# Linear attention and a routed expert layer on one core: features issued in pairs, rounds in groups, six feature banks, weights split on GpSimd

## The chip, the core and the metric

One NeuronCore of a Trainium2 chip runs the whole program. The metric is the device time of one execution in microseconds; a time here is the median of several runs, and a profile is one execution recorded by the hardware. Its engines work from queues of their own, in order, and meet only at semaphores: TensorE (PE, with its weight loads as PEld), VectorE (DVE), ScalarE (ACT), GpSimd (POOL) and SyncE (SP), which here issues the transfers.

## What is computed

Eight sequences of 256 tokens of width 128 go through one pre-norm block. First linear attention with 16 heads of width 8 and 128 features a head, then eight experts with hidden width 512, of which the two likeliest of a token count. Cut to what matters:

```python
q_p = elu(einsum('bhnd,hdf->bhnf', q, proj)) + 1.0
k_p = elu(einsum('bhnd,hdf->bhnf', k, proj)) + 1.0
kv = einsum('bhnf,bhnd->bhfd', k_p, v)
attn = einsum('bhnf,bhfd->bhnd', q_p, kv)
z = 1.0 / (einsum('bhnf,bhf->bhn', q_p, k_p.sum(axis=2)) + 1e-08)
x = x + (attn * z) @ W_out.T + b_out            # q, k, v from layernorm(x)
h = gelu(einsum('te,ieh->tih', layernorm(x), w1) + b1)
x = x + sum_i weights[t, i] * (einsum('tih,ihe->tie', h, w2) + b2)
```

## The kernel before

The work has three stages. In the first, four chunks of 512 tokens are normalized, transposed and multiplied by the weights of q, k and v; q and k are split into a high and a low half (`qk_hi`, `qk_lo`), and the projection weights too (lines 706 and 494). SyncE then stacks high, low and high rows into `stack` by transfers of 64 KB, twelve a batch (line 285), so that one product gives a feature at nearly full precision.

The second stage is the attention, a loop over the 8 sequences, called batches (`batches`, lines 231 to 237: batches 0 and 1 written out, 2 to 7 in a hardware loop with two bodies). Each engine runs the same list of 16 units u. Unit u on TensorE is one feature, `feature` (line 853): for u below 8 a 512-column product that gives key features of one half of the tokens for four heads, from 8 on two 256-column products that give query features. It goes to bank u mod 4 of `feat_ps` (`RING = 4`). ScalarE takes its exponential to `exps` (line 733), VectorE makes min(exp, 1) max the feature of it in `feats` (line 540, eight slots, `FR = 8`). Before it issues a feature TensorE waits for `feat_done`, so it is at most four features ahead of line 540.

Between the features TensorE puts the other work of the loop, at places fixed by the unit number in `body` (line 911):

- `kv_round` (line 866), eight a batch, K0 to K7: four 128x32 products side by side, one for each of four heads. One round stands behind each of units 4 to 11.
- `attn_round` (line 875), four a batch, A0 to A3, of the same form with 256 columns. A0 stands at the end of its batch behind unit 15, A1 to A3 behind units 2, 3 and 4 of the next batch.
- full-width transposes and one product: `atok_of` (behind unit 7), `xn2T_of` (9), `attnT_of` (11), the kv transposes (13), `y_of` (14). Apart from the kv transposes they serve the batch before, or the one before that.

The other engines have their shares at units of their own. ScalarE (line 729) copies the sums from PSUM: `atT` (5), `xn2T` (10), `kvT` (11), `attnT` (12), `kv_z` (13); behind units 2 and 3 it also casts the two high halves of an expert's weights, `w_hi` (line 745). VectorE (line 533) computes the denominators `den`, `rden` and `attn` (units 6, 7, 8), the sum `x1` (15) and the statistics of the second norm (0 and 1 of the batch after next). GpSimd (line 380) spreads v into `v_z`, applies the second norm (lines 397 to 405) and subtracts the low half of an expert's weights, `w_lo` (line 416), 1024 elements in each of 128 partitions. In batch 0 it also adds the output bias to x (line 410). SyncE (line 301) waits for the features of the batch before the last, stacks a batch, waits for `wlo_done` and loads one more expert into `w_raw`.

Behind the loop come the router's logits for 12 of 16 token tiles (line 960), A1 to A3 of the last batch, and the third stage: four groups of 512 tokens through eight experts (lines 970 to 1055), with the remaining router work in the first group. The eight PSUM banks are four of `feat_ps` and one each of `kv_ps`, `at_ps`, `mix_ps` and `x_ps`.

Of the kernel before, what the change touches and what calls it, by code (L numbers as in the profile page):

```python
# [20 lines left out]
F32 = mybir.dt.float32  # L21
# [6 lines left out]
P = 128  # L28
# [9 lines left out]
RING = 4  # L38
FR = 8
# [15 lines left out]
def build(nc, x, wqkvT, proj3, woT, bout, wr, wcat, b1, b2, ident, expert_no, gates_dram, out):  # L55
    with ExitStack() as ctx:
# [42 lines left out]
        xnT = exps[:, 0:2, :]  # L99
# [21 lines left out]
        gate_T = sb("gate_T", [E, 2, GT])  # L121
        res = sb("res", [P, TG, D])
# [92 lines left out]
        dve_met = sem("dve_met")  # L215
        pool_met = sem("pool_met")
# [5 lines left out]
        logits_at = ((0, T - TG, kv_ps), (T - TG, T, at_ps))  # L222
# [5 lines left out]

        def batches(eng, body):

            body(0, 0, 0, True, False, False)
            body(1, 1, 0, True, True, False)
            with eng.Fori(0, B // 2 - 1) as i:
                body(i * 2 + 2, 0, i + 1, True, True, True)
                body(i * 2 + 3, 1, i + 1, True, True, True)

        GATES_AT = {2: 0, 18: 1, 22: 2, 28: 3}

        def xnT_bank(c):
            return x_ps if c % 2 == 0 else kv_ps

        def gate_bank(q):

            return kv_ps if q == 0 else at_ps
# [16 lines left out]
        def _(sp):  # L265
# [32 lines left out]
            wcat_v = wcat.rearrange("(i k) p w n -> i k p w n", k=2)  # L298
            hi_k = qk_hi[:].bitcast(F32).rearrange("p s (i k n) -> p s i k n", n=N, k=2)
            lo_k = qk_lo[:].bitcast(F32).rearrange("p s (i k n) -> p s i k n", n=N, k=2)  # L300
            with sp.Fori(1, B // 2) as i:
                for k in range(2):

                    sp.wait_ge(feat_mm, i * (2 * U) + (k - 1) * U)
                    sp.sem_inc(sp_met)

                    sp.wait_ge(hi_done, i + 1)
                    sp.sem_inc(sp_met)
                    sp.wait_ge(lo_done, i + 1)
                    sp.sem_inc(sp_met)  # L310
                    stack_batch(i, k, hi_k[:, :, i, k, :], lo_k[:, :, i, k, :])

                    sp.wait_ge(wlo_done, i * 2 + (k - 1))
                    sp.sem_inc(sp_met)
                    sp.dma_start(w_raw[:, k, :, :], wcat_v[i, k]).then_inc(w_in[k], 16)
# [140 lines left out]
        def _(dve):  # L456
# [76 lines left out]
            def body(b, k, r, units, tail, norm):  # L533
                for u in range(U):
# [8 lines left out]
                    if norm and u == 0:  # L543
                        l2_stats_of(b - 2, k)
# [553 lines left out]
```

## Time and profile before

| | us |
|---|---|
| median of 3 runs | 341.41 |
| the three runs | 337.46, 341.41, 348.14 |
| span of the profiled execution | 335.4 |
| its own time | not listed; the span plus what lies around it |
| TensorE busy | 318.4 (95%) |
| VectorE busy | 275.7 (82%) |
| ScalarE busy | 227.4 (68%) |
| GpSimd busy | 110.0 (33%) |

The span runs from the first to the last recorded instruction; a run's time holds what lies around it too. Shares of busy time are means over three stages with different limits, so they are read stage by stage below. Products are pipelined and their recorded ends are modelled: a busy TensorE is not one at its peak, and the distance between two starts says more than a duration. The same holds on VectorE and ScalarE, where one instruction begins before the recorded end of the last.

### The profile page before, as it was taken

The numbers are of one execution on the slowest core, as the hardware profiler recorded it, in microseconds if no ns is written. First come the engines' busy times: TensorE is split into PE (matmuls) and PEld (weight loads), VectorE is DVE, ScalarE is ACT, GpSimd is POOL, SyncE is SP. The second block draws the span as 40 slices with busy tenths as digits, with TensorE's granted clock in tenths as the row PEclk, the third lists the DMA queues.
The fourth block names the chain that finished last, engine by engine and source line by source line (L and its number), as shares of the span: only waits on it lengthen the run. The fifth ranks groups of instructions, "written<-read, shape, count | busy, mean of one in ns | idle before, by whom it ended". The sixth has DMA issues, their size and how long they took to land.

```text
span 335.4 us, 6772 instructions
## 1 busy us (share of the span) xinstructions
PE 318.4 (95%) x1994; PEld 220.8 (66%) x1994; DVE 275.7 (82%) x547; ACT 227.4 (68%) x409; POOL 110.0 (33%) x117
## 2 busy tenths in 40 slices
PE   5987999999999999999899999999999999999995
PEld 2543455554655657677677777777777777787774
DVE  4798989998999897669779887888778888878884
ACT  1556988889889885766566766666666666666660
POOL 7672134263362463127472211131201213111220
PEclk9599999999999998799999999999999999999999
DMA  7634142443433300021210211221122212013011
GB/s 211 184 91 98 30 118 71 119 89 110 107 88 108 108 0 2 0 64 35 63 33 33 66 31 59 70 48 46 34 62 63 64 33 59 35 32 93 31 63 31
DMA packets 18997, 22.51 MB, mean 67 GB/s; under 512 B 2976, under 2 KB 13728, under 8 KB 18880
## 3 DMA queue, kind: packets, MB, share of 16 engines
q1 hardware_dynamic: 18976, 22.26, 24.0%
q8 instruction: 10, 0.16, 0.2%
q14 instruction: 11, 0.09, 0.1%
HBM read 14.84 MB, written 1.11 MB: 48 GB/s over the span
## 4 chain that ended last, share of the span: by engine, by line
PE 87%; DVE 4%; ACT 4%; issue 2%; DMA 1%; SPq 0%; ACTq 0%
PE feat_ps L974 27%; PE mix_ps L992 14%; PE x_ps L992 13%; PE feat_ps L857 7%; PE kv_ps L870 6%; PE at_ps L877 6%; PE feat_ps L861 4%; PE mix_ps L901 2%; PE feat_ps L826 2%; DVE proj_st L494 2%; ACT exps L733 1%; PE mix_ps L887 1%; DMA x_all<-x 1%; PE kv_ps L960 1%; PE kv_ps L999 1%
## 5 line engine op out<-in xcount | busy, mean ns | idle before, releaser
L780 ACT ACTIVATE feats<-feat_ps,b_s 128x512 f32<-128x512 f32 x128 | 88.1, 688 | 66.0 <-PE feat_ps L974 64.6
L540 DVE SCALAR_TENSOR_TENSOR feats<-exps,feat_ps 128x512 f32<-128x512 f32 x128 | 84.5, 680 | 9.3 <-ACT exps L733 6.1
L733 ACT ACTIVATE exps<-feat_ps 128x512 f32<-128x512 f32 x128 | 74.7, 612 | 15.7 <-PE feat_ps L861 8.5
L447 POOL TENSOR_TENSOR feats<-feats 128x512 f32<-128x512 f32 x26 | 33.8, 1299 | 128.3 <-DVE feats L669 128.3
L650 DVE CAST qk_hi<-feats 128x512 fp32r<-128x512 f32 x64 | 44.4, 694 | 28.7 <-ACT feats L780 28.6
L974 PE MATMUL feat_ps<-qk_hi,w_hi 128*128 128x512 f32 (+1 forms) x128 | 52.2, 408 | 0.0
L974 PE MATMUL feat_ps<-qk_lo,w_hi 128*128 128x512 f32 (+1 forms) x128 | 50.9, 398 | 0.0
L974 PE MATMUL feat_ps<-qk_hi,w_lo 128*128 128x512 f32 (+1 forms) x128 | 50.8, 397 | 0.0
L652 DVE TENSOR_TENSOR qk_lo<-feats,qk_hi 128x512 fp32r<-128x512 f32 x64 | 44.9, 702 | 2.8
L655 DVE TENSOR_TENSOR qk_lo<-feats,qk_hi 128x512 fp32r<-128x512 f32 x64 | 43.9, 686 | 0.0
L794 ACT CAST qk_hi<-feats 128x512 fp32r<-128x512 f32 x64 | 39.1, 611 | 0.0
L857 PE MATMUL feat_ps<-proj_st,stack 97*128 97x512 f32 x64 | 28.4, 482 | 3.7 <-DVE qk_lo L476 3.3
L861 PE MATMUL feat_ps<-stack,proj_st 97*128 97x256 f32 x128 | 28.9, 320 | 0.2 <-DVE feats L540 0.2
L974 PEld LDWEIGHTS feat_ps<-qk_hi,w_hi 128*128 128x128 f32 x128 | 24.3, 190 | 6.5 <-issue 1.1
L974 PEld LDWEIGHTS feat_ps<-qk_hi,w_lo 128*128 128x128 f32 x128 | 24.3, 190 | 5.9
L992 PE MATMUL mix_ps<-qk_hi,w_hi 128*128 128x512 f32 x64 | 26.5, 414 | 1.6 <-issue 1.1
L974 PEld LDWEIGHTS feat_ps<-qk_lo,w_hi 128*128 128x128 f32 x128 | 24.3, 190 | 5.3
L870 PE MATMUL kv_ps<-feats,v_z 128*32 128x128 f32 x512 | 27.1, 283 | 0.0
L992 PE MATMUL x_ps<-qk_hi,w_hi 128*128 128x512 f32 x64 | 25.7, 401 | 0.9 <-DVE qk_lo L652 0.6
L992 PE MATMUL mix_ps<-qk_hi,w_lo 128*128 128x512 f32 x64 | 25.3, 395 | 0.0
L992 PE MATMUL x_ps<-qk_lo,w_hi 128*128 128x512 f32 x64 | 25.3, 395 | 0.0
L992 PE MATMUL x_ps<-qk_hi,w_lo 128*128 128x512 f32 x64 | 25.2, 394 | 0.0
(114 smaller groups left out, 454.8 us busy)
## 6 DMA issues: line engine op xcount, KB each, us to landing
exps<-gates_dram SPq DMA_DIRECT2D x32, 256.0 KB, 3.1
w_raw<-wcat SPq DMA_DIRECT2D x8, 512.0 KB, 3.6
stack<-qk_hi SPq DMA_DIRECT2D x64, 64.0 KB, 2.0
stack<-qk_lo SPq DMA_DIRECT2D x32, 64.0 KB, 2.1
out<-res SPq DMA_DIRECT2D x4, 256.0 KB, 3.6
feats<-proj SPq DMA_DIRECT2D x1, 768.0 KB, 8.3
x_all<-x SPq DMA_DIRECT2D x2, 256.0 KB, 3.3
x_all<-x SPq DMA_DIRECT2D x1, 512.0 KB, 6.0
```

The lines of the kernel that those rows point to most:

```text
L540: dve.scalar_tensor_tensor(out=feats[:, u % FR, :], in0=exps[:, u % RING, :], scalar=1.0, in1=feat_ps[:, u % RING, :], op0=ALU.min, op1=AL ...
L650: dve.tensor_copy(gel_hi[:, c, :], gel[:, c, :]).then_inc(ghi_dve, 1)
L652: dve.tensor_tensor(gel_lo[:, c - 1, :], gel[:, c - 1, :], gel_hi[:, c - 1, :].bitcast(F32), ALU.subtract).then_inc(glo_done, 1)
L655: dve.tensor_tensor(gel_lo[:, c, :], gel[:, c, :], gel_hi[:, c, :].bitcast(F32), ALU.subtract).then_inc(glo_done, 1)
L733: act.activation(exps[:, u % RING, :], feat_ps[:, u % RING, :], ACT.Exp, bias=-1.0).then_inc(exp_done, 1)
L780: act.activation(gel[:, c, :], feat_ps[:, c, :], ACT.Gelu_apprx_tanh, bias=b1_s[:, e, c:c + 1]).then_inc(gelu_done, 1)
L794: act.copy(gel_hi[:, c - 1, :], gel[:, c - 1, :]).then_inc(ghi_act, 1)
L857: mm = pe.matmul(feat_ps[:, bank, :], stack[:, k, g, 1, j * P:(j + 1) * P], proj_st[:, g * 512:(g + 1) * 512], start=True, stop=True)
L861: mm = pe.matmul(feat_ps[:, bank, (h % 2) * N:(h % 2 + 1) * N], proj_st[:, h * F:(h + 1) * F], stack[:, k, h // HG, 0, :], start=True, sto ...
L870: mm = pe.matmul(kv_ps[32 * h:32 * h + 32, (g // 2) * F:(g // 2 + 1) * F], v_z[:, k, j, HG * g + h, :], feats[:, u, h * F:(h + 1) * F], st ...
L974: mm = pe.matmul(feat_ps[:, c, :], w[:, 0, e, lhs], xs[:, g, :], start=(i == 0), stop=(i == 2))
L992: mm = pe.matmul((x_ps, mix_ps)[e % 2][:], w[:, 1, e, lhs], xs[:, c, :], start=(c == 0 and i == 0), stop=(c == C - 1 and i == 2))
```

## The change

Features are issued in pairs, and the rounds behind them in groups: A0 and A1 of the last batch behind the first pair, A2 and A3 behind the third, K0 to K3 behind the fifth, K4 to K7 behind the seventh. The six feature banks take the places of four `feat_ps` banks, `x_ps` and one of `kv_ps` and `at_ps`; kv sums, attention sums and the kv transposes share `sum_ps`, `attnT` goes to `mix_ps`, and in the expert stage hidden units, the down product and the router use the six banks under other names (`hid_at`, `x_ps`, `aux_ps`). `feats` has twelve slots; line 540 waits for the rounds that used a slot by `used_by`. The denominators move to units 4 to 6, x1 to unit 14, the statistics to unit 15; ScalarE's copies of `attnT`, `kvT` and `xn2T` all stand behind unit 13, those of `kv_z` behind 15. The casts to `w_hi` leave ScalarE; GpSimd makes the high half of both weight blocks by one copy ahead of its subtraction. The hardware loops of the attention are written out, with constants for register values and without the extra semaphore increments. In the tail A0 and A1 stand ahead of the logits, A2 and A3 behind them.

```diff
-RING = 4
-FR = 8
+RING = 6
+FR = 12
...
-        xnT = exps[:, 0:2, :]
+        xnT = exps[:, 4:6, :]
...
-        gate_T = sb("gate_T", [E, 2, GT])
-        res = sb("res", [P, TG, D])
+        gate_T = exps[0:E, 3:5, :]
+        res = exps[:, 2, :].rearrange("p (t d) -> p t d", d=D)
...
-        kv_ps = ps("kv_ps", [P, 512])
-        at_ps = ps("at_ps", [P, 512])
+        sum_ps = ps("sum_ps", [P, 512])
         mix_ps = ps("mix_ps", [P, 512])
-        x_ps = ps("x_ps", [P, 512])
+        aux_ps = feat_ps[:, 2, :]
+        x_ps = feat_ps[:, 1, :]
+        hid_at = (3, 4, 5, 0)
...
+        def used_by(n):
+            u = n % U
+            return n // U * U + (u + 1 if u < 8 else 8 + (u - 8) // 2 * 2 + 2)
...
-            with sp.Fori(1, B // 2) as i:
-                for k in range(2):
...
+            for b in range(2, B):
+                k = b % 2
+                sp.wait_ge(feat_mm, (b - 1) * U)
+                sp.wait_ge(hi_done, b // 2 + 1)
+                sp.wait_ge(lo_done, b // 2 + 1)
+                stack_batch(b, k, hi_v[:, :, b, :], lo_v[:, :, b, :])
+                sp.wait_ge(wlo_done, b - 1)
+                sp.dma_start(w_raw[:, k, :, :], wcat[b]).then_inc(w_in[k], 16)
...
+            def split_of(e):
+                k = e % 2
+                pool.wait_ge(w_in[k], e // 2 * 16 + 16)
+                pool.tensor_copy(w_hi[:, :, e, :], w_raw[:, k, :, :]).then_inc(whi_done, 1)
+                pool.wait_ge(whi_done, e + 1)
+                pool.tensor_tensor(w_lo[:, :, e, :], w_raw[:, k, :, :], w_hi[:, :, e, :].bitcast(F32),
+                                   ALU.subtract).then_inc(wlo_done, 1)
+
+            for b in range(B):
+                vz_of(b)
+                if b >= 2:
+                    norm_of(b - 2)
+                if b == 0:
                     pool.wait_ge(consts_in, 16 * CONSTS)
                     pool.wait_ge(ln_xn, T)
                     pool.tensor_tensor(x_all[:], x_all[:],
...
-                if units:
-
-                    pool.wait_ge(whi_done, b * 2 + 2)
-                    pool.tensor_tensor(w_lo[:, :, b, :], w_raw[:, k, :, :], w_hi[:, :, b, :].bitcast(F32),
-                                       ALU.subtract).then_inc(wlo_done, 1)
+                split_of(b)
...
+            for b in range(B):
                 for u in range(U):
...
+                    n = b * U + u
+                    dve.wait_ge(exp_done, n + 1)
+                    if n >= FR:
+                        dve.wait_ge(feat_used, used_by(n - FR))
+                    dve.scalar_tensor_tensor(out=feats[:, n % FR, :], in0=exps[:, n % RING, :], scalar=1.0,
+                                             in1=feat_ps[:, n % RING, :], op0=ALU.min, op1=ALU.max
                                              ).then_inc(feat_done, 1)
-                    if norm and u == 0:
-                        l2_stats_of(b - 2, k)
-                    if norm and u == 1:
+                    if b >= 2 and u == 0:
                         l2_mv_of(b - 2)
-                    if tail and u == 6:
+                    if b >= 1 and u == 4:
                         den_of(b - 1)
-                    if tail and u == 7:
+                    if b >= 1 and u == 5:
                         rden_of(b - 1)
-                    if tail and u == 8:
+                    if b >= 1 and u == 6:
                         attn_of(b - 1)
-                    if tail and u == 15:
-                        if isinstance(b, int):
+                    if b >= 1 and u == 14:
+                        if b == 1:
                             dve.wait_ge(xb_done, 1)
-                        x1_of(b - 1, 1 - k)
+                        x1_of(b - 1, 1 - b % 2)
+                    if b >= 1 and u == 15:
+                        l2_stats_of(b - 1, 1 - b % 2)
...
+            for b in range(B):
                 for u in range(U):
...
-                    if units and u in (2, 3):
-
-                        w = u - 2
-                        act.wait_ge(w_in[k], r * 16 + 16)
-                        act.copy(w_hi[:, w, b, :], w_raw[:, k, w, :]).then_inc(whi_done, 1)
...
+                    if u == 13:
+                        if b >= 1:
+                            attnT_of(b - 1, mix_ps)
+                        kvT_of(b)
+                        if b >= 2:
+                            xn2T_of(b - 2, sum_ps)
+                    if u == 15:
+                        kvz_of(b)
...
+            def feature(b, u):
+                n, k = b * U + u, b % 2
+                bank = n % RING
+                if n >= RING:
+                    pe.wait_ge(feat_done, n - RING + 1)
...
+            for b in range(B):
+                if b:
+                    k, r = b % 2, b // 2
                     pe.wait_ge(stack_in[k], r * (12 * 16) + 12 * 16 * k)
...
+                for q in range(U // 2):
+                    for u in (2 * q, 2 * q + 1):
+                        if b == 0 and u == 2:
+                            pe.wait_ge(lo_done, CH)
+                        if b == 0 and u < 8 and u % 2 == 0:
+                            pe.wait_ge(stack_first[u // 2], 3 * 16)
+                        feature(b, u)
+                    if b == 0 and q == 0:
                         v_of(CH - 1)
...
+                    if b and q == 0:
+                        pe.wait_ge(kvz_sb, b)
+                        attn_rounds(b - 1, (0, 1))
+                    if b and q == 2:
+                        attn_rounds(b - 1, (2, 3))
+                    if b and q == 3:
+                        if b == 1:
+                            pe.wait_ge(consts_in, 16 * CONSTS)
+                            pe.wait_ge(v_done, CH)
+                        atok_of(b - 1)
+                    if q == 4:
                         pe.wait_ge(vz_done, b * 2 + 2)
...
+                        if b:
+                            pe.wait_ge(atT_sb, b)
+                        kv_rounds(b, (0, 1, 2, 3))
+                    if q == 6:
+                        if b >= 1:
+                            attnT_of(b - 1, mix_ps)
+                        if b >= 2:
+                            xn2T_of(b - 2, sum_ps)
+                        kv_rounds(b, (4, 5, 6, 7))
+                    if q == 7:
+                        if b >= 2:
                             pe.wait_ge(xn2T_sb, b - 1)
...
+                        kvz_of(b)
+                        if b >= 1:
+                            y_of(b - 1)
...
+            pe.wait_ge(kvz_sb, B)
+            attn_rounds(B - 1, (0, 1))
             logits_of(0)
-            pe.wait_ge(feat_done, B * U)
-            for g in (1, 2, 3):
-                attn_round(g)
+            attn_rounds(B - 1, (2, 3))
             pe.wait_ge(wlo_done, E)
```

`kv_rounds` and `attn_rounds` wait once for the last feature they need and then run the rounds of `kv_round` and `attn_round` one behind the other.

## Rows read from the trace of the kernel before

**Rows 1.** The page: its span, and TensorE's busy and clock in 40 slices.

```profile
span 335.4 us, 6772 instructions
...
PE   5987999999999999999899999999999999999995
...
PEclk9599999999999998799999999999999999999999
```

**Rows 2.** Windows: stretch, length, busy us (instructions) of each engine, clock; batches 1, 4.

```profile
core 0: us, PE busy (x) PEld busy (x) DVE busy (x) ACT busy (x) POOL busy (x), PEclk, DMA share, GB/s
38.74:51.70 12.96, 12.62 (x137) 6.94 (x133) 11.24 (x20) 11.24 (x24) 2.84 (x3) 1.00 0.40 103
...
77.65:90.62 12.97, 12.71 (x135) 7.15 (x135) 11.85 (x25) 11.26 (x25) 5.69 (x8) 1.00 0.40 101
```

**Rows 3.** The chain that ended last, one batch: start, us, piece.

```profile
94.19 0.22 PE kv_ps L870 x8
...
97.58 0.35 PE kv_ps L870 x8
97.94 0.43 PE feat_ps L861 x2
...
98.72 0.37 PE at_ps L908 x2
...
102.75 0.24 PE feat_ps L861 x2
```

**Rows 4.** VectorE's timeline in one batch: start, us, line, operation.

```profile
91.59 0.42 DVE L530 TENSOR_TENSOR x_cur<-mix_ps,x_all 128x256 f32<-128x256 f32 x1
91.92 0.68 DVE L540 SCALAR_TENSOR_TENSOR feats<-exps,feat_ps 128x512 f32<-128x512 f32 x1
92.52 0.48 DVE L505 BATCH_NORM_STATS2 stats<-x_cur 128x6 f32<-128x128 f32 x2
...
93.50 0.24 DVE L511 BATCH_NORM_AGGREGATE mv<-stats 128x2 f32<-128x6 f32 x2
...
97.38 0.19 DVE L516 TENSOR_SCALAR rden<-mix_ps 128x32 f32<-128x32 f32 x1
...
98.16 0.35 DVE L520 RECIPROCAL rden<-rden 128x32 f32<-128x32 f32 x1
...
98.97 0.41 DVE L524 TENSOR_TENSOR attn<-mix_ps,rden 128x256 f32<-128x256 f32 x1
```

**Rows 5.** Groups of batch 4: busy us, mean ns, idle before.

```profile
L733 ACT ACTIVATE exps<-feat_ps 128x512 f32<-128x512 f32 x17 | 10.0, 614 | 1.7 <-PE feat_ps L861 1.1 <-PE feat_ps L857 0.5
...
L416 POOL TENSOR_TENSOR w_lo<-w_raw,w_hi 128x1024 f32 x1 | 2.4, 2383 | 0.0
...
L403 POOL TENSOR_SCALAR xn<-x_cur,mv,rstd 128x128 f32<-128x128 f32 x2 | 1.6, 798 | 0.2 <-POOL rstd L399 0.2
...
L405 POOL COPY x_all<-x_cur 128x256 f32 x1 | 0.4, 397 | 0.0
...
L748 ACT COPY kvT<-kv_ps 128x256 f32<-128x256 f32 x1 | 0.4, 367 | 0.0
```

**Rows 6.** VectorE's timeline in batch 0: the first feature step, then 13 from the fifth.

```profile
28.22 0.69 DVE L540 SCALAR_TENSOR_TENSOR feats<-exps,feat_ps 128x512 f32<-128x512 f32 x1 [0.32 <-ACT exps L733]
...
32.27 8.33 DVE L540 SCALAR_TENSOR_TENSOR feats<-exps,feat_ps 128x512 f32<-128x512 f32 x13 [0.32 <-ACT exps L733]
```

**Rows 7.** Waits of SyncE's queue: us in total, times, longest.

```profile
SPq L305 <- PE feat_ps L861: 20.3, 6, 5.5
```

**Rows 8.** TensorE's timeline behind the loop: the logits, three attention rounds.

```profile
129.43 3.67 PE L960 MATMUL kv_ps<-wr_s,v_all 128*128 128x8 f32 x24
133.03 2.79 PE L877 MATMUL at_ps<-feats,kv_z 128*32 128x256 f32 x24
```

**Rows 9.** Windows, one microsecond behind the loop; columns as in rows 2.

```profile
132.00:133.00 1.00, 1.00 (x6) 1.00 (x5) 0.00 (x0) 0.00 (x0) 0.77 (x2) 0.50 0.00 0
```

**Rows 10.** Timeline ahead of the loop: GpSimd's bias addition, VectorE's split of projection weights.

```profile
18.82 4.55 POOL L410 TENSOR_TENSOR x_all<-x_all,bout_s 128x2048 f32<-128x2048 f32 x1 [0.25 <-DVE feats L470]
...
20.44 5.07 DVE L494 TENSOR_TENSOR proj_st<-feats,proj_st 32x2048 fp32r<-32x2048 f32 x1
```

More of the change, by code:

```diff
@@ L726, in xn2T_of @@
                 act.wait_ge(xn2T_ps, b + 1)
[L727 to L735 removed]
+                act.copy(xn2T_v[:, b, :], bank[:, N:2 * N]).then_inc(xn2T_sb, 1)
@@ new lines, in kvT_of, with kvz_of @@
+            def kvT_of(b):
+                act.wait_ge(feat_used, b * U + 8)
+                act.copy(kvT[:], sum_ps[:, 0:2 * F]).then_inc(kvT_sb, 1)
+            def kvz_of(b):
+                act.wait_ge(kvz_ps, b + 1)
+                src = sum_ps[:, 2 * F:4 * F].rearrange("p (s h l c) -> p l s h c", s=2, h=HG, l=2)
+                dst = kv_z[:].rearrange("p (s l h) c -> p l s h c", s=2, l=2)
+                for l in range(2):
+                    cp = act.copy(dst[:, l, :, :, SLOT * l:SLOT * l + SLOT], src[:, l])
+                cp.then_inc(kvz_sb, 1)
@@ L736, in body @@
+            act.wait_ge(pool_set, 4)
+            for b in range(B):
+                for u in range(U):
+                    n = b * U + u
+                    act.wait_ge(feat_mm, n + 1)
+                    act.activation(exps[:, n % RING, :], feat_ps[:, n % RING, :], ACT.Exp,
+                                   bias=-1.0).then_inc(exp_done, 1)
+                    if b == 0 and u == 1:
                         v_of(CH - 1)
-                    if tail and u == 5:
+                    if b >= 1 and u == 5:
@@ L749, in body @@
-                    if tail and u == 12:
-                        attnT_of(b - 1)
-                    if units and u == 13:
-                        act.wait_ge(kvz_ps, b + 1)
-                        src = kv_ps[:, 2 * F:4 * F].rearrange("p (s h l c) -> p l s h c", s=2, h=HG, l=2)
-                        dst = kv_z[:].rearrange("p (s l h) c -> p l s h c", s=2, l=2)
-                        for l in range(2):
-                            cp = act.copy(dst[:, l, :, :, SLOT * l:SLOT * l + SLOT], src[:, l])
-                        cp.then_inc(kvz_sb, 1)
@@ new lines, in attn_rounds @@
+            def attn_rounds(b, gs):
+                pe.wait_ge(feat_done, b * U + 8 + 2 * gs[-1] + 2)
+                for g in gs:
+                    at = [(b * U + 8 + 2 * g + i) % FR for i in range(2)]
+                    for h in range(HG):
+                        mm = pe.matmul(sum_ps[32 * h:32 * h + 32, (g // 2) * N:(g // 2 + 1) * N],
+                                       kv_z[:, HG * g + h, :], feats[:, at[h // 2], (h % 2) * N:(h % 2 + 1) * N],
+                                       start=(g % 2 == 0), stop=(g % 2 == 1))
+                    mm.then_inc(feat_used, 2)
@@ L882, in atok_of, with kvz_of @@
+            def kvz_of(b):
+                pe.wait_ge(kvT_sb, b + 1)
+                for s in range(2):
+                    mm = pe.transpose(sum_ps[:, (2 + s) * F:(3 + s) * F], kvT[:, s * F:(s + 1) * F], ident_s[:])
+                mm.then_inc(kvz_ps, 1)
             def atok_of(b):
                 pe.wait_ge(atT_sb, b + 1)
+                if b:
+                    pe.wait_ge(x1_done, b)
                 for j in range(TPB):
```

213 lines of the change are left out of this document (60 added, 153 removed).

## The prediction

> **What bounds the kernel now.** I read the page first: span 335.4 us, and a granted clock near full speed except at the start and in two slices in the middle [rows 1]. Then the windows view, cut at the batch boundaries. It splits the span into three parts: some 27 us of input and projections, eight attention batches (batch 1 begins at 38.74, seven batches of 12.97 end at 129.5), then the experts. The expert part keeps its instructions; only the PSUM banks under it have other names. So the change is decided in the attention batches, each 12.97 us once the pipeline runs [rows 2]. In one batch TensorE's busy time leaves only 0.26 us, but VectorE fills 11.85 of 12.97 and ScalarE 11.26, so a second limit is close behind the first.
>
> The chain of waits over one batch runs on TensorE almost alone, in short pieces [rows 3]. The reader is to compare equal work in different places. A feature (one 512-column product or two of 256 columns) costs 0.43 us where it stands among kv rounds, 0.24 where it follows other full-width work. A kv round costs 0.35 between features, but 0.22 where it follows an attention round directly. So every stretch of kv or attention rounds pays 0.13 at one end and 0.19 at the other, some 0.33 us with the rounding. There are 11 such stretches in a batch now: A1, A2, A3 with K0, K1 to K7 alone, A0. That is 3.6 us of a batch spent on switching.
>
> The timeline of VectorE gives the second limit [rows 4]. When work is waiting, the next instruction starts some 0.08 us before the recorded end of the last: the sum of x1 takes 0.42 and its follower starts 0.33 later, the feature step (the min/max of line 540) takes 0.68 and its follower starts 0.60 later. By starts a batch costs VectorE 16 x 0.60 = 9.60, x1 0.33, and, each duration less 0.08, two stats 0.40, two aggregates 0.16, den 0.11, rden 0.27 and attn 0.33. Sum 11.20; with 0.1 for the shortest ones, whose follower can't start so early, I take 11.3.
>
> **The change part by part.**
>
> *Groups.* After, a batch has four stretches of rounds (A0A1, A2A3, K0-3, K4-7), so seven switches go: 7 x 0.33 = 2.3 us. TensorE needs 12.71 - 2.3 = 10.4 us a batch [rows 2, 3]. What is late next is VectorE at 11.3.
>
> *Two at a time, six banks.* The waits move. A feature may run six ahead of line 540 instead of four: 6 x 0.60 = 3.6 us of VectorE work in flight. The longest TensorE stretch without a feature is after the seventh pair: two pairs of transposes at up to 0.37 each [rows 3] and K4-7 at 0.35 + 3 x 0.22 = 1.0, together 1.75 us. In that gap ScalarE, strictly in order, stands behind its copies of attnT, kvT and xn2T: exp 14 is queued behind the kvT copy, which waits for K7. Two copies of 256 columns at 0.37 and an exp at 0.61 [rows 5] come on top, so the hole is 1.75 + 0.74 + 0.61 = 3.1 us against 3.6 in flight. It fits by half a microsecond. The two other new couplings: den, now after feature step 4, waits for the transposes behind A2A3, and x1, now after step 14, waits for y, which TensorE issues after feature 15. Counted from the same prices each has some 0.4 us to spare. As the spare is of the size of one semaphore hop, I charge 0.13 us a batch for bubbles; bounds 0 and 1.0 (both copies uncovered, 0.74, with the 0.26 that TensorE idles in a batch today on top).
>
> Batches 1 to 7: 12.97 -> 11.43, 1.54 x 7 = 10.8 us off.
>
> *High weights to GpSimd.* ScalarE loses two casts a batch. From batch 1 on that is off the path, as ScalarE is not the next limit. In batch 0 it is on it: feature steps 0 to 4 stand 1 us apart, 28.22 to 32.27 [rows 6], where 4 x 0.60 = 2.4 and one copy of v, put at 0.5 between the 256-column copy and the exp, would do. 1.15 us off; I take 1.2 with the tighter pitch behind it (13 steps in 8.33, 0.64 each). On GpSimd comes one copy of 128x1024 a batch, which no row shows. From below: the copy of 128x256 takes 0.397 us at best, and four times as much can hardly be under 1.0; from above, at the rate of its two-scalar operation (128x128 in 0.80), 6.4 [rows 5]. I take 1.6, four times the 256-column copy, the same operation. GpSimd then works 5.69 + 1.6 = 7.3 of 11.4 us [rows 2]: hidden. Queued behind it on GpSimd are the low half (2.38, [rows 5]) and the next v_z; a w_raw load on SyncE waits for the low half. SyncE now idles 20.3 us over six batches at the wait of line 305, 3.4 each [rows 7]; with batches 1.5 us shorter and the same twelve issues it keeps near 1.9. I cost it at nothing; gone cover would make each batch wait for its stack.
>
> *Unrolled loops.* The bodies of batches 2 to 7 become straight code without the extra semaphore increments. Batch 1 was straight already and a looped batch takes as long (12.96 and 12.97, [rows 2]); for SyncE, GpSimd and the others I take 0, between -0.1 and +0.1 a batch.
>
> *The tail.* Now A0 is done when the logits start, and three rounds follow them, 2.79 us at the half clock that the logits leave behind [rows 8, 9]. After, A0A1 stand before the logits but wait for kv_z, which ScalarE writes after exp 15; TensorE has no features left to fill that wait. One round fewer behind the logits takes 0.9 off; the wait and A1 ahead of them, from feature 15 on, I put at 1.4 (exp 15 at 0.61, two copies at 0.4, one round at 0.4). That is +0.5 us; bounds -0.9 and +1.9.
>
> *Sum.* -10.8 - 1.2 + 0.5 = -11.5 us. The profiled execution's own time is not among the three runs; with the 2.1 us by which the fastest run (337.46) exceeds the span I set it at 337.5, an estimate. Against it the sum is 326.0. The median of the runs shown, 341.41, lies 3.9 us above. The edit takes the same stalls out of each of these runs, so the forecast for a median is 341.4 - 11.5 = **329.9 us**.
>
> **A rule weighed.** VectorE's split of the projection weights (line 494) took 5.07 us. It began at 20.44, while GpSimd's addition of line 410 ran from 18.82 to 23.37 [rows 10]: 2.93 us of standing and 2.14 of work fit that. In the kernel before GpSimd then waits for ScalarE's cast. After, its split of expert 0 follows at once, ahead of the first features. The Trainium skill, "SBUF — State Buffer", section "Who interferes with whom", says that a VectorE instruction with two SBUF inputs and a GpSimd instruction that reads SBUF exclude each other for the whole instruction, and that whoever issues first wins. By that rule line 494 may stand through the new copy too; the trace agrees with the exclusion (2.93 us) and doesn't show who goes first when one already waits. The loop is free of it: line 540 reads one input from PSUM and keeps its 0.68 us beside the low split.
>
> **Rivals.**
> 1. *The port.* If GpSimd's copy and subtraction (1.6 + 2.38) go ahead of line 494, features start 4.0 us later: 329.9 + 4.0 = 333.9. For it: the copy is queued right behind. Against: line 494 has been waiting for 2.9 us by then.
> 2. *Chains take the place of the switches.* The copies between exp 13 and exp 14, or den's wait, cost the full bound, 1.0 a batch: 0.87 x 7 = 6.1 of the gain gone, 336.0. For it: ScalarE's strict order and margins of half a microsecond. Against: two more banks.
> 3. *GpSimd becomes the bound,* the change not bringing what it should: at 6.4 us the copy makes its batch 12.1, with its wait for the aggregates some 12.5: 1.1 x 7 = 7.5 lost, 337.4. Against: it is a plain copy.
> 4. *The other side: the clock.* TensorE idles more (10.4 of 11.4 us). Where the clock is granted at 0.50, as at 132 us behind the logits [rows 9], the streaming part of a batch (features 16 x 0.24, kv 8 x 0.22, attention 4 x 0.46, the half of 2.79 / 3: 7.4 us) doubles, and TensorE takes 17.8 us, no longer hidden under 11.4: +6.4 each. From the second such batch on the gain is eaten (12.8 against 11.5): 329.9 + 12.8 = 342.7 us with two, 349.1 with three. Against: in the first attention batch TensorE had holes already and the clock row shows full speed [rows 1].
>
> **How the numbers follow.** Forecast 0.66; rival 1 0.08, rival 2 0.14, rival 3 0.05, the clock 0.07. About 2% is what a measurement of this kernel can tell from no change, 6.8 us here. The forecast is faster unless the bubbles reach 0.8 a batch (0.04 of its 0.66 lies there), and rival 1 mostly is: 0.62 + 0.06 + a little of rival 2, 0.02, make 0.70. The rest of these cases, with rival 3, is within 2%, 0.23. The clock gives 0.07 slower. Lower end: no bubble, tail at -0.9, from 341.4: 327.6; from the fastest run's base 3.9 lower, 323.7. Upper end: rival 2, 336.0, with a microsecond: 337.
>
> **What would show it right or wrong.** Right: batches of 11.3 to 11.6 us in the windows view; VectorE with almost no idle time before line 540 between 40 and 115 us; TensorE idle over 0.8 us a batch; kv rounds back to back at 0.22; the first feature step near 28.2 us; half clock only at the logits. Rival 1: line 494 at 7 to 9 us and the first feature step near 32. Rival 2: VectorE's idle time before step 14, before den or before x1, released by ScalarE's exp or by TensorE. Rival 3: GpSimd's copy over 5 us and TensorE waiting at xn2T or v_z. The clock: 0.50 inside 40 to 110 us. The forecast is wrong if batches stay over 12.3 us.

## The result and the profile after

Measured beside each other on one chip, four runs each: 325.25 us with the change (324.91 to 326.0), 339.91 us before (337.46 to 348.14). The ratio is 0.961, 95% interval 0.955 to 0.967. Some executions run at a lower granted clock and take longer: medians here are over all runs, ratios over the others alone. The profiled execution of the changed kernel took 325.19 us; its page begins:

```profile
span 321.7 us, 6219 instructions
...
PE   6886999999999999998999999999999999999995
...
PEclk9797999999999999999999999999999999999999
```

The span is 13.7 us shorter than in [rows 1], and the dip of the clock in slices 16 and 17 is gone; a new one stands in slice 4, ahead of the loop. The windows view, one batch (between two sums of x1), one stretch behind the loop and one ahead of it, columns as in [rows 2] (a clock of 0.50 is the lower of TensorE's two levels):

```profile
71.83:83.29 11.46, 10.85 (x139) 7.30 (x141) 11.15 (x26) 9.92 (x23) 6.72 (x9) 1.00 0.45 117
119.00:121.00 2.00, 2.00 (x20) 2.00 (x20) 0.25 (x2) 0.00 (x0) 1.75 (x4) 1.00 0.00 0
28.00:30.00 2.00, 2.00 (x9) 1.90 (x9) 1.28 (x2) 1.22 (x4) 2.00 (x4) 0.50 0.44 105
```

A batch has gone from 12.97 to 11.44, from one sum of x1 to the next. TensorE has 0.6 us to spare in it, VectorE 0.3. The timeline of TensorE (start, us) shows the groups, then the tail:

```profile
71.81 1.07 PE L863 MATMUL sum_ps<-feats,kv_z 128*32 128x256 f32 x16
...
75.94 0.66 PE L881 MATMUL mix_ps<-ident_s,atT 128*128 128x128 f32 x4 [0.28 <-ACT atT L696]
...
77.00 1.08 PE L852 MATMUL sum_ps<-feats,v_z 128*32 128x128 f32 x32
...
83.25 1.07 PE L863 MATMUL sum_ps<-feats,kv_z 128*32 128x256 f32 x16
...
117.55 1.07 PE L863 MATMUL sum_ps<-feats,kv_z 128*32 128x256 f32 x16 [0.43 <-ACT kv_z L715]
118.55 2.85 PE L950 MATMUL feat_ps<-wr_s,v_all 128*128 128x8 f32 x24
121.33 1.07 PE L863 MATMUL sum_ps<-feats,kv_z 128*32 128x256 f32 x16
122.33 0.50 PE L964 MATMUL feat_ps<-qk_hi,w_hi 128*128 128x512 f32 x1
```

Four kv rounds take 1.08 together, where one alone among features cost 0.35 [rows 3]; A0A1 repeat after 11.44 (71.81, 83.25). In the tail logits and rounds run at full clock, against [rows 8, 9]. VectorE, first its groups between 40 and 115 us (busy, mean ns, idle before and its releaser), then its timeline:

```profile
L520 DVE SCALAR_TENSOR_TENSOR feats<-exps,feat_ps 128x512 f32<-128x512 f32 x106 | 66.0, 674 | 0.0
...
L497 DVE TENSOR_SCALAR rden<-mix_ps 128x32 f32<-128x32 f32 x7 | 1.3, 192 | 2.1 <-PE mix_ps L881 2.1
```

```profile
19.87 5.67 DVE L477 TENSOR_TENSOR proj_st<-feats,proj_st 32x2048 fp32r<-32x2048 f32 x1
...
28.24 1.28 DVE L520 SCALAR_TENSOR_TENSOR feats<-exps,feat_ps 128x512 f32<-128x512 f32 x2 [0.32 <-ACT exps L723]
30.60 1.88 DVE L520 SCALAR_TENSOR_TENSOR feats<-exps,feat_ps 128x512 f32<-128x512 f32 x3 [1.07 <-ACT exps L723]
...
76.63 0.19 DVE L497 TENSOR_SCALAR rden<-mix_ps 128x32 f32<-128x32 f32 x1 [0.30 <-PE mix_ps L881]
...
117.89 0.68 DVE L520 SCALAR_TENSOR_TENSOR feats<-exps,feat_ps 128x512 f32<-128x512 f32 x1
```

Inside the loop the feature step (now line 520) never waits. The only idle time is at den (line 497), released by the transposes of line 881: 2.1 us over seven batches, 0.63 in batch 1, none in batch 2 and 0.30 in each of the others. The stretch in which den does not wait, from the x1 at 49.30 to that at 60.37, takes 11.07. GpSimd's timeline holds the new copy, the first one and a later one:

```profile
23.32 3.11 POOL L386 CAST w_hi<-w_raw 128x1024 fp32r<-128x1024 f32 x1
...
29.30 1.04 POOL L386 CAST w_hi<-w_raw 128x1024 fp32r<-128x1024 f32 x1
```

To divide the 13.7 us, three rows of the kernel before are needed beside [rows 6], from its timelines of VectorE and TensorE:

```profile
39.26 1.34 DVE L540 SCALAR_TENSOR_TENSOR feats<-exps,feat_ps 128x512 f32<-128x512 f32 x2
...
129.29 1.28 DVE L540 SCALAR_TENSOR_TENSOR feats<-exps,feat_ps 128x512 f32<-128x512 f32 x2
...
135.75 0.80 PE L974 MATMUL feat_ps<-qk_hi,w_hi 128*128 128x512 f32 x1
```

The second step of the last pair, the last of the loop, begins 0.60 behind its start, at 129.89. From the first feature step to the last: 101.67 before (28.22 to 129.89), 89.65 after (28.24 to 117.89), 12.02 less. From there to the first expert product: 5.86 before, 4.44 after, 1.42 less. Expert part: 199.65 before, 199.37 after, 0.28 less. The first feature step comes 0.02 later, and the sum is 13.7.

### The profile page after: what moved, and what is told of

Read it like the earlier page. It is cut to its first block, busy times and chain, and to the rows that moved or that the text cites. A ratio compares the mean times of both kernels' runs of the same rounds, so it can differ in the third digit from the quotient of the medians.

```text
span 321.7 us, 6219 instructions
## 1 busy us (share of the span) xinstructions
PE 301.6 (94%) x1994; PEld 221.4 (69%) x1994; DVE 270.6 (84%) x547; ACT 216.4 (67%) x393; POOL 120.4 (37%) x125
## 4 chain that ended last, share of the span: by engine, by line
PE 75%; ACT 10%; DVE 8%; DMA 3%; issue 2%; SPq 1%; ACTq 0%
PE feat_ps L964 27%; PE mix_ps L982 15%; PE feat_ps L982 14%; ACT exps L723 6%; PE sum_ps L852 5%; PE feat_ps L840 3%; DMA feats<-proj 3%; PE sum_ps L863 3%; PE feat_ps L836 2%; DVE proj_st L477 2%; DVE feats L520 2%; PE mix_ps L881 1%; PE feat_ps L950 1%; ACT atT L696 1%; DVE attn L505 1%
## 5 line engine op out<-in xcount | busy, mean ns | idle before, releaser
L520 DVE SCALAR_TENSOR_TENSOR feats<-exps,feat_ps 128x512 f32<-128x512 f32 x128 | 79.4, 676 | 1.4 <-ACT exps L723 1.4
L723 ACT ACTIVATE exps<-feat_ps 128x512 f32<-128x512 f32 x128 | 68.2, 614 | 11.3 <-PE feat_ps L836 7.0
L982 PE MATMUL feat_ps<-qk_hi,w_hi 128*128 128x512 f32 x64 | 25.7, 402 | 1.1 <-DVE qk_lo L629 0.9
L982 PE MATMUL feat_ps<-qk_hi,w_lo 128*128 128x512 f32 x64 | 25.3, 395 | 0.0
L982 PE MATMUL mix_ps<-qk_lo,w_hi 128*128 128x512 f32 x64 | 25.3, 395 | 0.0
L982 PE MATMUL feat_ps<-qk_lo,w_hi 128*128 128x512 f32 x64 | 25.2, 394 | 0.0
L840 PE MATMUL feat_ps<-stack,proj_st 97*128 97x256 f32 x128 | 23.6, 306 | 1.6 <-DVE feats L520 1.6
L836 PE MATMUL feat_ps<-proj_st,stack 97*128 97x512 f32 x64 | 21.6, 444 | 3.3 <-DVE qk_lo L459 3.3
```

Of the source, the lines that this page charges most:

```text
L520: dve.scalar_tensor_tensor(out=feats[:, n % FR, :], in0=exps[:, n % RING, :], scalar=1.0, in1=feat_ps[:, n % RING, :], op0=ALU.min, op1=AL ...
L723: act.activation(exps[:, n % RING, :], feat_ps[:, n % RING, :], ACT.Exp, bias=-1.0).then_inc(exp_done, 1)
L836: mm = pe.matmul(feat_ps[:, bank, :], stack[:, k, g, 1, j * P:(j + 1) * P], proj_st[:, g * 512:(g + 1) * 512], start=True, stop=True)
L840: mm = pe.matmul(feat_ps[:, bank, (h % 2) * N:(h % 2 + 1) * N], proj_st[:, h * F:(h + 1) * F], stack[:, k, h // HG, 0, :], start=True, sto ...
L982: mm = pe.matmul((x_ps, mix_ps[:])[e % 2], w[:, 1, e, lhs], xs[:, c, :], start=(c == 0 and i == 0), stop=(c == C - 1 and i == 2))
```

## The experiments

Three questions: does the gain come from the groups, the lead or both; what sets the batch now; and where do the copies of the high weights belong. Each kernel was timed beside the kernel before, which had a median of 337.56, 339.06 or 338.42 us in the three sessions. Only in the second was the changed kernel timed again; elsewhere it is compared through its first 325.25 us.

> The changed kernel itself, for comparison on the same chip with the three that follow: ratio near 0.961 to the kernel before, batches of 11.44 us, 0.30 us of waiting at den in each.

It took 325.39 us, ratio 0.960 (0.955 to 0.965): the result repeats.

**Banks without groups.** Six banks and twelve slots stay, and each round stands alone behind a single feature, near the places it had before: A0 to A3 behind units 1, 2, 4 and 5, K0 to K6 behind 7 to 13, K7 behind the transposes that follow.

```diff
-                        attn_rounds(b - 1, (0, 1))
+                    if b and u in (1, 2, 4, 5):
...
+                        attn_rounds(b - 1, ({1: 0, 2: 1, 4: 2, 5: 3}[u],))
...
-                        kv_rounds(b, (0, 1, 2, 3))
+                    if 7 <= u < 14:
+                        kv_rounds(b, (u - 7,))
```

> The changed kernel with its six banks and twelve slots, but every kv and attention round alone behind a single feature: 12 stretches a batch in place of 4. Theory (switching is what went): 8 x 0.33 = 2.6 us more for TensorE, 10.85 to some 13.4 less the holes that it fills, batches of 12.8 to 13.4 us, +10 to +13 us. Rival (the two further banks bring the gain): batches under 11.9, less than +3.5 us.

Measured 340.95 us, ratio 1.016 (1.004 to 1.029). Its windows row of a batch and three pieces of TensorE's timeline:

```profile
78.16:91.51 13.35, 13.21 (x137) 6.90 (x135) 11.32 (x24) 10.77 (x23) 6.73 (x9) 1.00 0.37 100
```

```profile
85.15 0.43 PE L852 MATMUL sum_ps<-feats,v_z 128*32 128x128 f32 x8
85.50 0.50 PE L840 MATMUL feat_ps<-stack,proj_st 97*128 97x256 f32 x2
85.94 0.43 PE L852 MATMUL sum_ps<-feats,v_z 128*32 128x128 f32 x8
```

TensorE is full again, with a kv round and a feature each 0.79. There are twelve stretches here and eleven before: 12.97 + 0.33 = 13.30 by the price of a stretch, 13.35 measured. Two more banks and four more slots alone buy nothing; the slots were not tried apart from the banks.

**Groups with a lead of four.** The order stays grouped, but TensorE may run only four features ahead.

```diff
-                if n >= RING:
-                    pe.wait_ge(feat_done, n - RING + 1)
+                if n >= 4:
+                    pe.wait_ge(feat_done, n - 4 + 1)
```

> The changed kernel with its groups, but TensorE waits for feature step n-4 as in the kernel before, so that two of six banks give no lead. Theory: the hole behind the seventh pair, 3.1 us from prices, meets 4 x 0.60 = 2.4 us of VectorE work in flight: +0.7 a batch, 12.1 us, +5 us (3 to 8). Rival (banks are idle weight): under +1 us. Rival (banks are the whole gain): all of it gone, +13.

Measured 340.68 us, ratio 1.010 (1.006 to 1.014), batches of 13.25. VectorE's timeline over the end of one batch and the start of the next:

```profile
79.43 0.69 DVE L520 SCALAR_TENSOR_TENSOR feats<-exps,feat_ps 128x512 f32<-128x512 f32 x1 [0.86 <-ACT exps L723]
...
85.71 0.19 DVE L497 TENSOR_SCALAR rden<-mix_ps 128x32 f32<-128x32 f32 x1 [1.16 <-PE mix_ps L881]
```

I had expected one hole and 5 us more; there are two holes, at step 14 and at den, and all of the gain is gone. Groups alone buy nothing either: what the switches give back, the holes take. The gain is in the pair, groups and lead: batches of 12.97 with neither, 13.35 and 13.25 with one, 11.44 with both. All three kernels with one or both also have the weight copies on GpSimd; what those are worth follows below.

**Groups with a lead of five,** the same edit with 5 for 4, to size both holes.

> The changed kernel, TensorE kept to five features ahead of VectorE in place of six (four gave batches of 13.25 us, with VectorE standing 1.16 us at den and 0.86 at step 14, six give 11.44 with 0.30 at den). One feature more in flight is 0.60 us of VectorE's work. If two holes of these sizes decide, each is shortened by 0.60: batches of about 11.15 + 0.56 + 0.26 = 12.0 us, the time near 329 us. If the prediction's single hole of 3.1 us decides, 3.0 us in flight nearly cover it and batches are 11.5 us, the time near 326 us. If a lead below six loses the pairing altogether (features wait one by one, and the switches come back), batches are near 13.2 us and the time 339 us.

Measured 331.73 us, ratio 0.979 (0.971 to 0.987). A0A1 on TensorE, then the two waits on VectorE:

```profile
63.49 1.07 PE L863 MATMUL sum_ps<-feats,kv_z 128*32 128x256 f32 x16
...
75.53 1.07 PE L863 MATMUL sum_ps<-feats,kv_z 128*32 128x256 f32 x16
```

```profile
68.32 0.19 DVE L497 TENSOR_SCALAR rden<-mix_ps 128x32 f32<-128x32 f32 x1 [0.55 <-PE mix_ps L881]
...
74.69 0.69 DVE L520 SCALAR_TENSOR_TENSOR feats<-exps,feat_ps 128x512 f32<-128x512 f32 x1 [0.27 <-ACT exps L723]
```

12.04 us a batch where the two holes gave 12.0, and the waits are those expected, 0.55 and 0.27 for 0.56 and 0.26. The time is 2.7 us above the 329 expected. Of that 1.9 us lie ahead of batch 1 in the profiled execution, where its A0A1 start at 39.72 and not at 37.78 as in the changed kernel; the rest is open.

**More work on VectorE.** Four extra statistics instructions a batch, whose results nobody uses.

```diff
+        junk = sb("junk", [P, 4, 6])
...
+                        for i in range(4):
+                            dve.bn_stats(junk[:, i, :], x1_cur[:, 1 - b % 2, i % 2, :])
```

> The changed kernel with four more statistics instructions on VectorE behind unit 15 of batches 1 to 7, their results unused: 4 x 0.20 = 0.8 us more work a batch on VectorE alone. Theory (VectorE is the limit): each batch 0.6 to 0.8 us longer, some 12.2, +4.5 to +5.5 us. Rival (TensorE or the chain over ScalarE is the limit): the work falls into waits, under +1.5 us.

Measured 327.85 us, ratio 0.975 (0.969 to 0.982), batches of 11.82. VectorE's timeline:

```profile
72.86 0.85 DVE L539 BATCH_NORM_STATS2 junk<-x_cur 128x6 f32<-128x128 f32 x4
73.63 0.67 DVE L521 SCALAR_TENSOR_TENSOR feats<-exps,feat_ps 128x512 f32<-128x512 f32 x1
...
76.74 0.18 DVE L498 TENSOR_SCALAR rden<-mix_ps 128x32 f32<-128x32 f32 x1
```

Neither number came in: 2.6 us more than the changed kernel lie between theory and rival, because both have a part. The four cost 0.77 to the start of the next, the batch only 0.38: the rest went into the wait at den, which is gone. VectorE by itself needs 11.82 - 0.77 = 11.05, so the changed kernel is held up by den's chain, by 0.4.

**Den one unit later,** with rden and attn at 5, 6, 7 in place of 4, 5, 6.

```diff
-                    if b >= 1 and u == 4:
+                    if b >= 1 and u == 5:
                         den_of(b - 1)
...
```

> The changed kernel with den, rden and attn one unit later on VectorE (units 5, 6, 7). Theory (the 0.30 us at den is the whole slack between VectorE's own work, 11.13 us, and the batch): the wait goes, batches of 11.1 to 11.2 us, 7 x 0.3 = 2 us faster than the changed kernel. Rival (the hole moves on to another step of the same chain, as attn now ends 0.6 us later and TensorE waits for it ahead of the kv rounds): no change, within 0.5 us.

Measured 322.95 us, ratio 0.952 (0.947 to 0.956), 2.4 us below the changed kernel of the same session. A batch takes 11.05, as in the next kernel, which has the same order in the loop and shows the rows.

**Den later, and the projection split first.** Before it adds the output bias, GpSimd waits until VectorE has split the projection weights.

```diff
+                    pool.wait_ge(proj_split, 2)
                     pool.wait_ge(consts_in, 16 * CONSTS)
```

> As the kernel with den one unit later, and GpSimd waits for VectorE's split of the projection weights before it adds the output bias. Theory (that split stands 2.9 us behind GpSimd's addition because both read SBUF): the split takes 2.1 instead of 5.7 us, the first feature comes at 24 to 24.5 us instead of 27.0, 2 to 3 us faster than the kernel with den later alone, 4 to 5 faster than the changed kernel. Rival (the split is slow by itself, or the first feature waits for the transfers): the split stays over 4 us or the first feature at 27, no gain.

Measured 320.78 us, ratio 0.945 (0.940 to 0.951), the best of the study and 2.2 us below the kernel with den later alone, as expected. VectorE's timeline, ahead of the loop and in it, then TensorE's behind it:

```profile
20.93 2.28 DVE L478 TENSOR_TENSOR proj_st<-feats,proj_st 32x2048 fp32r<-32x2048 f32 x1
...
25.89 1.22 DVE L460 TENSOR_TENSOR qk_lo<-feat_ps,qk_hi 128x1024 fp32r<-128x1024 f32 x1 [1.39 <-ACT qk_hi L673]
27.03 5.58 DVE L521 SCALAR_TENSOR_TENSOR feats<-exps,feat_ps 128x512 f32<-128x512 f32 x9
...
69.33 0.67 DVE L521 SCALAR_TENSOR_TENSOR feats<-exps,feat_ps 128x512 f32<-128x512 f32 x1
...
74.03 0.17 DVE L498 TENSOR_SCALAR rden<-mix_ps 128x32 f32<-128x32 f32 x1
...
80.38 0.67 DVE L521 SCALAR_TENSOR_TENSOR feats<-exps,feat_ps 128x512 f32<-128x512 f32 x1
```

```profile
112.88 1.07 PE L864 MATMUL sum_ps<-feats,kv_z 128*32 128x256 f32 x16 [0.43 <-ACT kv_z L716]
...
116.66 1.45 PE L864 MATMUL sum_ps<-feats,kv_z 128*32 128x256 f32 x16
118.04 0.80 PE L965 MATMUL feat_ps<-qk_hi,w_hi 128*128 128x512 f32 x1
```

Den waits no more and a batch takes 11.05 (69.33, 80.38), with VectorE at work all the time. The split takes 2.28 where it took 5.67. TensorE's first feature starts at 24.76 and not at 27.05, near the 24 to 24.5 expected, but VectorE's first feature step only at 27.03, not 28.24: of the 3.4 us 1.2 reach it, as VectorE then waits 1.39 us for ScalarE's high half of the last chunk. Another 1.1 come at the third step, which no longer waits as the one at 30.60 in the changed kernel did: TensorE stands only 0.82 us ahead of the loop, in place of 3.30, and its clock stays at 1.00. The three rows of the tail are needed further down.

**Casts back on ScalarE,** behind units 2 and 3 as before; GpSimd only subtracts.

```diff
-                pool.wait_ge(w_in[k], e // 2 * 16 + 16)
-                pool.tensor_copy(w_hi[:, :, e, :], w_raw[:, k, :, :]).then_inc(whi_done, 1)
-                pool.wait_ge(whi_done, e + 1)
+                pool.wait_ge(whi_done, e * 2 + 2)
...
+                    if u in (2, 3):
+                        act.wait_ge(w_in[b % 2], b // 2 * 16 + 16)
+                        act.copy(w_hi[:, u - 2, b, :], w_raw[:, b % 2, u - 2, :]).then_inc(whi_done, 1)
```

> The changed kernel with the two casts to the high weights back on ScalarE behind units 2 and 3, GpSimd only subtracts. Theory (VectorE sets the batch, but it waits 0.30 us a batch at den for the chain A2A3, copy of atT, transposes): the casts stand ahead of the copy of atT, so that chain ends about 1 us later and VectorE waits for it: 11.44 to about 12.3 us a batch, +6 us in batches 1 to 7 and +1 in batch 0, some +7 us in all. Rival (only the sum of an engine's work counts; ScalarE goes from 9.9 to 10.9 us, still under 11.44): at most +1.7 us.

Measured 332.9 us, ratio 0.989 (0.979 to 1.000), batches of 12.48. TensorE and VectorE:

```profile
81.50 0.66 PE L882 MATMUL mix_ps<-ident_s,atT 128*128 128x128 f32 x4 [1.30 <-ACT atT L694]
...
82.19 0.19 DVE L495 TENSOR_SCALAR rden<-mix_ps 128x32 f32<-128x32 f32 x1 [0.99 <-PE mix_ps L882]
```

Two casts push the copy of `atT` back; the transposes wait 1.30 for it in place of 0.28, and den behind them 0.99 in place of 0.30. VectorE also waits 0.26 for an exponential just before. So with groups and lead in place the move to GpSimd is worth 12.48 - 11.44 = 1.04 us a batch, which the prediction put at nothing from batch 1 on; without it the pair would have brought 0.5 of the 1.5.

**The same casts behind units 8 and 9,** to tell ScalarE's sum of work from its place in the chain.

> The changed kernel with the casts to the high weights back on ScalarE, but behind units 8 and 9, not 2 and 3: there they come behind the copies of kv and ahead of exp 9 and 10, after the attention sums atT have been copied. If what counted in the run with the casts back behind units 2 and 3 (batches of 12.48 us, +1.05) was the chain through atT to den, then batches stay within 0.3 us of 11.44, batch 0 and the high weights cost at most 1 us, and the time lies 0 to 3 us above the changed kernel's (325 to 328.5 us). If what counted was ScalarE's sum of work, the place makes no difference and the time is again near 333 us.

Measured 326.5 us, ratio 0.964 (0.957 to 0.971). ScalarE, and VectorE in the same batch:

```profile
79.76 0.61 ACT L729 CAST w_hi<-w_raw 128x512 fp32r<-128x512 f32 x1
...
79.03 0.19 DVE L495 TENSOR_SCALAR rden<-mix_ps 128x32 f32<-128x32 f32 x1 [0.31 <-PE mix_ps L882]
```

Batches are 11.44 again, den waits 0.31. ScalarE's work is the same as in the last run: the place was all.

**Logits first.** In the tail the logits go ahead of all four rounds.

```diff
+            pe.wait_ge(feat_done, B * U - 4)
+            logits_of(0)
             pe.wait_ge(kvz_sb, B)
             attn_rounds(B - 1, (0, 1))
-            logits_of(0)
```

> The changed kernel with the tail's order put back: logits ahead of all four attention rounds. Theory (which clock the tail gets hangs on the order): the clock falls to 0.50 within the logits as in the kernel before, four rounds and the first products run at half, +1.5 to +3 us. Rival (the fall comes in some executions of either order): where the clock stays up, the logits fill the wait for kv_z and the tail is some 1 us shorter; medians within 1 us of the changed kernel.

Measured 324.48 us, ratio 0.959 (0.953 to 0.965), against 0.960 (0.955 to 0.965) for the changed kernel of the session: no difference. TensorE, and the clock behind the logits:

```profile
116.77 2.74 PE L950 MATMUL feat_ps<-wr_s,v_all 128*128 128x8 f32 x24
119.44 3.32 PE L863 MATMUL sum_ps<-feats,kv_z 128*32 128x256 f32 x32
122.69 0.75 PE L965 MATMUL feat_ps<-qk_hi,w_hi 128*128 128x512 f32 x1
```

```profile
120.00:122.00 2.00, 2.00 (x24) 1.04 (x20) 1.51 (x13) 1.77 (x3) 1.90 (x4) 0.50 0.00 0
```

The logits ran at full speed and most of the rounds behind them at half; the first expert product starts at 122.69, against 122.33 in the changed kernel. What the order costs or gives is smaller than these medians can tell.

**The kernel before, loops written out.** Only lines 233 to 237 change; the loop of SyncE, which is not among them, stays as it was.

```diff
+            for b in range(B):
+                body(b, b % 2, b // 2, True, b >= 1, b >= 2)
```

> The kernel before with the loops over the batches of all engines written out, nothing else: the increments and waits of the looped form stay. The prediction's step: 0, between -0.1 and +0.1 us a batch, so the time is that of the kernel before within 1 us and batches stay at 12.97 us. Rival: the loop's branches and register waits cost something on TensorE or VectorE, 0.3 us a batch, some 2 us in all.

Measured 341.81 us, ratio 1.012 (1.002 to 1.022). Batches are 12.98 (the sums of x1 at 55.13 and 68.11), so on TensorE, VectorE, ScalarE and GpSimd the loop's form costs nothing there. The time was expected within 1 us of the kernel before and is 3.4 above it. The 2.5 us of its longer span stand ahead of batch 1: the first feature step came at 29.69, not 28.22, and the clock was at 0.50 from 29 to 31 us. Whether the longer code had a part in that was not settled; the changed kernel, written out too, has its first step at 28.24.

**The kernel before, copies on GpSimd.** One copy a batch in place of ScalarE's two casts.

```diff
...
+                    pool.tensor_copy(w_hi[:, :, b, :], w_raw[:, k, :, :]).then_inc(whi_done, 1)
+                    pool.wait_ge(whi_done, b + 1)
...
-                        act.copy(w_hi[:, w, b, :], w_raw[:, k, w, :]).then_inc(whi_done, 1)
```

> The kernel before with the casts to the high weights on GpSimd (one copy of 128x1024 a batch), nothing else. If in the kernel before TensorE alone sets the batch, batches stay at 12.97 us and only batch 0 gets shorter, by some 1 us: 338 to 339 us where the kernel before has 339.9. Rival: ScalarE's place in the chain holds up the kernel before as well (as it did by 1.05 us a batch in the changed kernel with the casts back): batches of 12.5 us or less, 3 us or more off.

Measured 337.21 us, ratio 0.994 (0.989 to 0.998). VectorE's first feature steps:

```profile
27.95 0.69 DVE L543 SCALAR_TENSOR_TENSOR feats<-exps,feat_ps 128x512 f32<-128x512 f32 x1 [0.32 <-ACT exps L736]
29.01 0.69 DVE L543 SCALAR_TENSOR_TENSOR feats<-exps,feat_ps 128x512 f32<-128x512 f32 x1 [0.37 <-ACT exps L736]
29.99 2.48 DVE L543 SCALAR_TENSOR_TENSOR feats<-exps,feat_ps 128x512 f32<-128x512 f32 x4 [0.29 <-ACT exps L736]
```

Steps 2 to 5 now follow each other after 0.6 us, and step 4 comes 3.2 us behind step 0 in place of 4.05. Later batches, at a clock of 1.00, take 12.97 (the sums of x1 at 72.06 and 85.02). In the kernel before, the casts cost only in batch 0, and the same move is worth some 7.5 us behind the other edits (332.9 against 325.25).

## Why the prediction was right, and where its steps were off

It said 11.5 us off; 13.7 of span and 14.7 of median came off. (The three runs it started from have a median 1.5 us above that of the four.) In the main the mechanism came as forecast: the switches go, VectorE is the next limit, six banks cover the longest stretch. Two steps were wrong, den's slack and the weight casts, and neither showed in the time. Of the 2.2 us by which the span's gain exceeds the forecast 1.9 are the tail.

**Groups and VectorE as next limit.** 11.43 a batch was forecast and 11.44 came; over the seven batches, from the first step of batch 1 to the last of the loop, 11.1 us went where 10.8 were forecast. That the batch fits to 0.01 is luck: two of its terms were off and cancelled. VectorE needs 11.05 by itself (more work on VectorE, den later), not 11.3: the 0.1 for short instructions isn't there, and a feature step follows the last after 0.59. And the bubble is 0.39, not 0.13. TensorE at 10.85 got 1.86 back in place of 2.3; that was hidden.

**The hole behind the seventh pair.** Put at 3.1 us against 3.6 in flight. The runs size it: a lead of four (2.4 us) left 0.86, of five (3.0) 0.27, so it is 3.3 us long and covered by six. This step held, with 0.3 to spare and not 0.5.

**Den.** "Counted from the same prices each has some 0.4 us to spare" failed for den: with six features in flight it is 0.30 late in most batches. Its hole is 3.55 us by the leads of four and five (2.4 + 1.16, 3.0 + 0.55), yet 0.30 stays at six: I read it as the chain from A2A3 over ScalarE's copy of `atT` to the transposes, which more features in flight don't shorten; a lead of seven was not run. One unit later it costs nothing. x1 waits nowhere; that half of the step held.

**High weights.** "From batch 1 on that is off the path" was right for the kernel before (its batches stay at 12.97 with the copies moved) and wrong for the changed one: left where they stood, ScalarE's casts would have made each batch 1.04 us longer, through den. The forecast came out although this term stood at nothing, because the 11.43 of the batch already supposed that no engine but VectorE holds it. The copy took 1.04 in place of 1.6, hidden from batch 1 on; rival 3 is refuted. SyncE's waits for features sum to 15.9 us over six batches (10.5 and 5.4), against 20.3 [rows 7]: the cover is there.

**Batch 0.** 1.2 was forecast. From its first step to the first of batch 1 (the second of the pair at 39.26, begun some 0.6 behind it; the fifteenth of the 19 from 30.60) 28.22 to 39.9 became 28.24 to 39.0: 0.9 off. The row at 30.60 shows a new wait of 1.07: with the clock at 0.50 between 28 and 30 us the last chunk's v took 1.86 us, not 1.05, ahead of the exponentials.

**Rival 1, the port.** VectorE's split ended at 25.54, before at 25.51; the copy behind it took 3.11 instead of 1.04. So GpSimd stood for 2.1 us, VectorE, which had waited since 19.87, went first, and the features were not late. In the Trainium skill, "SBUF — State Buffer", section "Who interferes with whom", it is said that issue order decides who blocks: the trace agrees, the longer waiting instruction went first. What I had not priced is the standing itself, which the kernel before has too: 3.4 us of the split, of which a wait of GpSimd wins back 1.2 at the first feature step and 2.2 in the time. The run shows that the split is slow only beside GpSimd's work, and not where the two get in each other's way.

**The tail.** This is the mis-sized term: +0.5 forecast (bounds -0.9 and +1.9), -1.4 measured, outside both. The step took "2.79 us at the half clock that the logits leave behind" and charged the wait for `kv_z` from the last feature step on. In this execution the clock stayed up (0.50 in [rows 9], 1.00 at 119 to 121), and the wait was 0.43, ending ahead of that step. Priced at full clock on both sides, the kernel before would have needed 129.43 + 2.78 + three rounds at 0.5 = 133.7, 3.8 behind its last step, and the order alone costs 0.6 us, about the 0.5 of the step. That last sum is worked out, not run. The clock's part is not the order's alone. The run with logits first, most of its rounds at half clock, took 4.98 (117.71 to 122.69). And of ten traces with the changed order, the changed kernel's twice, the stretch from A0A1 to the first expert product takes 4.8 in seven, where the clock stays at 1.00 to its end, and 5.16 (112.88 to 118.04, den later and the projection first), 5.33 (single rounds) and 5.90 (the changed kernel again) in three, where it falls within the logits or A2A3. So up to 1.1 of the -1.4 hang on how this execution went. In the three traces of the order before it falls within the logits each time; whether the order puts the fall off is open.

**Rivals 2 and 4.** Rival 2 came in at 0.39 us a batch of its 1.0. Its full form, and more, appears as soon as one support is taken away: a lead of four adds 1.8 us a batch, the casts back 1.04. The clock of rival 4 stayed at 1.00 in the loop.

## What to carry to other kernels

Before grouping work between the pieces of a pipeline, count how long the longest stretch without a piece is and give the pipeline that much in flight; neither edit is worth anything alone here, and both together were worth 1.5 us a batch, once the casts had left the chain. When one limit falls, reread every consumer's place on the next engine: a wait one unit too early cost 0.4 us a batch, and a copy at the wrong place in a strict queue 1.04 at an unchanged sum. An edit that measures as nothing on the old kernel can still be a condition of the next.

## What I had not expected of the hardware

- The granted clock behind the logits differs between executions of the same kernel: the changed kernel kept 1.00 there in its first profile and was at 0.50 from 122 to 128 us in its second, with the same instructions before. It also fell ahead of the loop, to 0.50 at 28 to 30 us, behind 3.30 us in which TensorE had waited for VectorE; the kernel before waited 3.27 us at the same place and kept 1.00. With the projection split first, where the wait was 0.82, it kept 1.00.
- GpSimd's copy of 128x1024, a cast to the type of the high half, took 1.04 us, 2.6 times the plain copy of 128x256 (0.397, [rows 5]) for four times the elements.
